# One order of steps, one assignment of PSUM banks and one set of filler matmuls replaced by another

## The chip, the cores and the metric

The kernel runs on 1 core of one Trainium2 chip. The time is that of the device in microseconds (us) for one execution of the whole program. Three executions of the kernel before took 936.84, 939.72 and 940.72 us; their median is 939.72. The engines are PE (TensorE, matmuls), DVE (VectorE), ACT (ScalarE), POOL (GpSimd) and SP (SyncE, which here only issues transfers). Each engine takes its instructions strictly in the order in which the program lists them, and engines wait for each other by semaphores.

## The reference

Eight sequences of 256 rows by 128 features pass through four layers. Each layer adds a gated cross-attention (16 heads of 8 features, keys and values from a context of 256 rows) and a gated feed-forward part, each of a normalised x:

```python
x = x + jnp.tanh(g_xattn[0]) * _L0_xattn_ref(_layernorm(x, axis=-1), ctx_1024, ctx_1024, ...)
x = x + jnp.tanh(g_ffn[0]) * _L0_ffn_ref(_layernorm(x, axis=-1), L0_ffn_w_router, L0_ffn_w_block)
...
x = x + jnp.tanh(g_ffn[3]) * _L3_ffn_ref(_layernorm(x, axis=-1), L3_ffn_weight, L3_ffn_bias)
```

In layer 2 the attention is causal. In layer 3 only the 51 queries of the highest mean normalised score attend (a top-k per head); the others give zero. The feed-forward parts are: layer 0, a matrix and gelu for the top 192 rows; layer 1, eight experts with top 2 and a shared expert; layer 2, eight experts of hidden size 512 with top 2 and a shared one; layer 3, a product of operands that are rounded to a six-bit grid in blocks of 32.

## The kernel before, in words

The work of each sequence (called batch b, 0 to 7) is written out in `stream_steps` (L109) as a list of steps (step, b, layer l, part). Four batches at a time have their own tiles in SBUF (s = b % 4). The steps that matter here:

- stats and norm: mean and variance on DVE, then POOL's power L724 and scaling L731 into h.
- turn: PE transposes h (L1003), ACT copies it to hT (L830).
- keys, query: one product on PE (L1073, L1106), two copies by ACT (L861, L866), a split into three bf16 terms on POOL (L714, L717, L719), and transfers by SP into k_st and q_st.
- maxima: PE makes scores into two neighbouring banks (L1023), DVE takes their maxima over the keys (L1639). max_parts and max_turn bring them, transposed (L1147, L830 and a transfer), into q_st.
- attend and weigh: PE makes the scores transposed (L1045) into two banks, ACT takes the exponential (L899), PE multiplies by the values (L1059).
- heads, heads_turn, project: transposes (L1166), division on DVE (L1658, L1667), transpose, product (L1010).
- The experts of layer 2 are computed per pair of batches on gathered rows: scatter (POOL L764), fetch, turn_in (L1260), weights (POOL L776), rows_hidden (L1266, ACT L965), rows_out (L1276, DVE L1751), keep (a transfer to y_rows), collect (POOL issues four gathers L783 per batch), join (DVE L1757).
- key_rows, key_unit, key_mean, query_rows, choose: the selection of layer 3, with POOL's power L806 and PE's L1093.
- quantise: the six-bit rounding of layer 3, on DVE (L1307 to L1329) and POOL (L801).

Three tables set the order and the places:

- `TURNS_TAKEN` (L165) is a string of 2410 digits. Digit i names the batch whose next step comes i-th. The resulting `SCHEDULE` is one global order, and each of the five engines walks through it and issues its part of each step. So the table fixes the order of all queues at once.
- `BANKS_TAKEN` (L262) is a string of 1821 digits. PSUM has 8 banks, and each step that takes banks takes the next digits, in the order of the schedule. `bank_holders` (L322) finds for each take who read that bank last, and PE waits for that read (`wait_bank`, L989). Maxima and heads take two neighbouring banks.
- `SCRATCH` (L286) puts filler matmuls ahead of named steps on PE: n products of the tile zeros with itself, 128x512 bf16, into the bank that the step is about to take (`scratch`, L993, in the trace L997). Nobody reads the result. `VALUES_SCRATCH` (L294) puts seven more into the first keys step. Eight fillers at L975 start the kernel.

The tables hold numbers alone; no planner runs in the kernel.

## Time and profile before

| | before |
|---|---|
| median of 3 | 939.72 us |
| the profiled execution | 939.72 us, span 938.0 |
| granted clock of TensorE over the span | 0.961 |
| PE busy | 827.9 us (88%), 7627 instructions |
| DVE busy | 701.4 us (75%) |
| POOL busy | 596.0 us (64%) |
| ACT busy | 587.1 us (63%) |

An engine's busy time is the time in which at least one of its instructions runs. The granted clock is the share of 2.4 GHz that TensorE had; 0.50 is its lower level, 1.2 GHz. The chain of waits is followed back from the last instruction, at each step to what released it.

### The profile page before, as it was taken

The page shows a single profiled execution, that of the slowest core. Times are in us where ns is not written, and L with a number is a line of the kernel's source. Part 1 is how long each engine was busy: PE and PEld are TensorE (multiplying, and loading weights), DVE is VectorE, ACT ScalarE, POOL GpSimd, SP SyncE. Part 2 cuts the span into 40 slices and gives each one's busy share as a digit, 9 for nine tenths or more (in the row PEclk, how much of TensorE's full clock was granted, in tenths as well). Part 3 has the DMA queues.
Part 4 walks back from the last instruction along what each step waited for, and adds up shares of the span by engine and source line. Part 5 has one row for each costly group of instructions (what it writes and reads, how often), then busy time and mean ns, then how long its engine had stood idle before and what let it go on. Part 6 is the DMA issues. An engine that isn't in the chain of part 4 may idle for free.

```text
span 938.0 us, 21784 instructions
## 1 busy us (share of the span) xinstructions
PE 827.9 (88%) x7627; PEld 525.7 (56%) x7627; DVE 701.4 (75%) x2168; ACT 587.1 (63%) x1454; POOL 596.0 (64%) x751
## 2 busy tenths in 40 slices
PE   8698899989889769997897899989999985797796
PEld 4244358845679425693344357646577954593333
DVE  7997978975752579668999998888683515746997
ACT  2586786567767436762784587776776674268180
POOL 6437548869677785667556537465878658755634
PEclk9898999999999978999999999999999998999698
DMA  5523433221121211223102121111112111311100
GB/s 137 137 77 109 122 105 91 70 64 41 46 67 33 74 35 28 70 64 82 31 21 58 42 54 39 34 36 37 28 45 66 42 49 40 88 36 41 28 4 23
DMA packets 89578, 53.90 MB, mean 57 GB/s; under 512 B 10103, under 2 KB 86416, under 8 KB 89472
## 3 DMA queue, kind: packets, MB, share of 16 engines
q1 hardware_dynamic: 82608, 40.27, 16.2%
q0 software_dynamic: 4272, 10.98, 4.1%
q10 hardware_dynamic: 2592, 1.26, 0.5%
q8 instruction: 63, 1.03, 0.5%
q14 instruction: 43, 0.35, 0.1%
HBM read 17.15 MB, written 9.04 MB: 28 GB/s over the span
## 4 chain that ended last, share of the span: by engine, by line
PE 38%; DVE 24%; POOL 16%; ACT 7%; issue 7%; DMA 5%; SPq 1%; POOLq 0%; DVEq 0%; ACTq 0%
DVE mx L1639 11%; PE banks L1059 5%; PE banks L1266 4%; PE banks L1276 4%; PE banks L1195 4%; POOL h L731 3%; ACT probs L899 3%; PE banks L1023 3%; POOL probs L783 3%; PE banks L1045 3%; PE banks L1010 3%; POOL x_rows L764 2%; PE banks L1003 2%; PE banks L1205 2%; POOL rn L806 2%
## 5 line engine op out<-in xcount | busy, mean ns | idle before, releaser
L1639 DVE TENSOR_REDUCE mx<-banks 128x4 f32<-128x1024 f32 (+1 forms) x240 | 282.9, 1214 | 17.5 <-PE banks L1023 14.1
L899 ACT ACTIVATE probs<-banks 128x512 f32<-128x512 f32 (+1 forms) x512 | 258.3, 587 | 54.8 <-PE banks L1045 53.1
L1059 PE MATMUL banks<-probs,v_aug 128*9 128x256 f32 (+1 forms) x2048 | 151.0, 374 | 16.4 <-ACT probs L899 7.2
L1023 PE MATMUL banks<-k_st,q_st 64*128 64x256 bf16 (+1 forms) x1024 | 93.3, 279 | 32.5 <-DVE mx L1639 14.5
L724 POOL TENSOR_TENSOR rstd<-veps,mhalf 128x2 f32<-128x2 f32 x64 | 46.5, 728 | 105.0 <-DVE veps L1586 104.2
L830 ACT ACTIVATE hT<-banks 128x256 f32<-128x256 f32 (+1 forms) x128 | 47.9, 383 | 102.7 <-PE banks L1003 85.1
L1045 PE MATMUL banks<-q_st,k_st 64*128 64x256 bf16 (+1 forms) x1024 | 93.9, 268 | 6.8 <-DMA q_st<-mT 3.5
L731 POOL TENSOR_SCALAR h<-xs,mv,rstd 128x128 f32<-128x128 f32 x112 | 91.7, 824 | 5.9
L806 POOL TENSOR_TENSOR rn<-ss,mhalf 128x32 f32<-128x32 f32 x16 | 88.0, 5501 | 10.3 <-DVE ss L1373 10.3
L714 POOL TENSOR_TENSOR resid<-resid,parts 128x256 f32<-128x256 f32 x64 | 42.9, 670 | 62.2 <-ACT resid L866 61.8
L1023 PEld LDWEIGHTS banks<-k_st,q_st 64*128 64x128 bf16 x1024 | 36.0, 96 | 82.1 <-DVE mx L1639 23.8
L1195 PE MATMUL banks<-hT,fc_sb 128*128 128x256 f32 x320 | 78.2, 389 | 0.0
L1045 PEld LDWEIGHTS banks<-q_st,k_st 64*128 64x128 bf16 x1024 | 33.5, 94 | 76.0 <-issue 29.5
L1059 PEld LDWEIGHTS banks<-probs,v_aug 128*9 128x9 f32 x2048 | 33.1, 89 | 73.8 <-ACT probs L899 28.4
L756 POOL TENSOR_TENSOR xs<-xs,raw 128x256 f32<-128x256 f32 x72 | 52.5, 730 | 25.8 <-ACT raw L940 23.0
L1276 PE MATMUL banks<-wall,probs 128*128 x480 | 64.2, 277 | 1.0 <-ACT probs L965 1.0
L790 POOL TENSOR_SCALAR_AFFINE_SELECT probs<-probs 128x512 f32<-128x512 f32 x64 | 40.5, 647 | 37.9 <-ACT probs L899 37.8
L1195 PEld LDWEIGHTS banks<-hT,fc_sb 128*128 128x128 f32 x320 | 58.9, 193 | 8.9 <-issue 1.1
L1751 DVE COPY raw<-banks 128x128 f32<-128x128 f32 x60 | 17.0, 288 | 61.6 <-PE banks L1276 61.5
L1276 PEld LDWEIGHTS banks<-wall,probs 128*128 128x128 f32 x480 | 58.5, 192 | 2.9 <-issue 2.7
L861 ACT ACTIVATE parts<-banks,bcol 128x256 bf16<-128x256 f32 x64 | 30.3, 474 | 43.5 <-PE banks L1073 20.9
L997 PE MATMUL banks<-zeros 128*128 128x512 bf16 x214 | 56.1, 409 | 0.0
(232 smaller groups left out, 1774.5 us busy)
## 6 DMA issues: line engine op xcount, KB each, us to landing
k_st<-parts SPq DMA_DIRECT2D x192, 64.0 KB, 2.1
q_st<-parts SPq DMA_DIRECT2D x186, 64.0 KB, 2.1
wall<-in_w POOLq DMA_DIRECT2D x16, 256.0 KB, 3.5
y_rows<-raw SPq DMA_DIRECT2D x28, 128.0 KB, 2.0
raw<-x_rows SPq DMA_DIRECT2D x12, 256.0 KB, 3.6
x_rows<-zeros SPq DMA_DIRECT2D x2, 960.0 KB, 6.6
fc_sb<-in_fc POOLq DMA_DIRECT2D x6, 256.0 KB, 4.1
x_in<-in_x SPq DMA_DIRECT2D x8, 128.0 KB, 3.8
```

The source lines that it names most:

```text
L731: ins = nc.gpsimd.tensor_scalar(h[s][:, r, :], (x_in if l == 0 else xs)[s][:, r, :], mv[s][:, r, 0:1], rstd[s][:, r:r + 1], ALU.subtract, ...
L756: nc.gpsimd.tensor_tensor(xs[s][:, :, :].rearrange("p t d -> p (t d)"), xs[s][:, :, :].rearrange("p t d -> p (t d)"), raw[s][:, n % OUT_RI ...
L806: nc.gpsimd.tensor_tensor(rn[s][:, :], ss[s][:, :], mhalf[:, :], ALU.pow)\
L830: nc.scalar.activation(dst, src, func).then_inc(sems["b_read"], 1)
L899: nc.scalar.activation(probs[s][:, part % UNIT_RING, 2 * a:2 * a + 2, 0:n], b_bank(w, a + 1)[:, 0:2 * n].rearrange("p (j q) -> p j q", j=2 ...
L997: nc.tensor.matmul((a_bank if kind == "a" else b_bank)(w, 1).rearrange("p (h q) -> p h q", h=2), zeros[:, 0:P], zeros_twice, start=True, s ...
L1023: ins = nc.tensor.matmul(a_bank(w, a + 1)[:, i * keys:(i + 1) * keys], head_rows(q_st, s, a, hp0 + i, r * P, P), head_rows(k_st, s, a, hp0 ...
L1045: ins = nc.tensor.matmul(b_bank(w, a + 1)[:, j * n:(j + 1) * n], head_rows(k_st, s, a, 2 * g + j, t * P, P), head_rows(q_st, s, a, 2 * g + ...
L1059: ins = nc.tensor.matmul(c_bank(b, l, u // 4)[VW * i:VW * i + VR, g % 2, q0:ROWS], v_aug[s][:, t, 4 * g + i, :], probs[s][:, u % UNIT_RING ...
L1195: ins = nc.tensor.matmul(a_bank(w, k + 1)[:, a * ROWS:(a + 1) * ROWS], fc1_sb[:, 2 * part + k, a, :], hT[s][:, :], start=True, stop=True)
L1276: ins = nc.tensor.matmul(a_bank(w, 1)[:, 0:D], rows_mid(b, part)[:, c, :], second[:, c * D:(c + 1) * D], start=c == 0, stop=c == HC - 1)
L1639: nc.vector.tensor_reduce(mx[s][:, r, :, hp0:hp0 + n], banks[:, first:first + 2, :].rearrange("p a (n k) -> p a n k", n=n), AX.X, ALU.max) ...
```

## The change

All three tables are replaced; the steps, the engines' instructions for each step and all sizes stay. Of the tables a line or two stands here:

```diff
 TURNS_TAKEN = """
-0003020312103121100122002000000001110103101101312132010002100010112103020202220222003100311011312031
...
+0001023002122010310312130000030010020011011101123010110020011002100130120200202321022031110132221011
...
 BANKS_TAKEN = """
-1023546016724350167234015623016745231067450201673452301672345670134570163745260123456012364503612703
...
+1022010123546740420456723145126741245671244567123450167302450126452167042351674512674512346750167013
...
 SCRATCH = {
-    ("query", 0, 0, 0): 7, ("turn", 1, 0, 0): 19, ("query", 2, 0, 0): 3, ("max_turn", 0, 0, 0): 4,
-    ("attend", 0, 1, 0): 4, ("attend", 1, 2, 0): 2, ("attend", 3, 2, 0): 10, ("maxima", 0, 3, 0): 2,
-    ("attend", 0, 3, 0): 10, ("maxima", 5, 0, 0): 18, ("turn", 2, 3, 0): 9, ("attend", 4, 0, 0): 7,
-    ("turn", 6, 0, 0): 3, ("max_turn", 4, 1, 0): 21, ("attend", 4, 1, 0): 7, ("attend", 7, 2, 0): 5,
-    ("turn", 7, 6, 0): 3, ("maxima", 4, 3, 0): 14, ("turn_in", 7, 2, 0): 11, ("turn", 6, 3, 0): 4,
-    ("max_turn", 6, 3, 0): 3, ("attend", 6, 3, 0): 2, ("attend", 7, 3, 0): 4, ("heads_turn", 7, 3, 0): 3,
-    ("turn", 5, 7, 0): 32}
+    ("maxima", 1, 0, 0): 3, ("maxima", 0, 3, 0): 4, ("attend", 4, 0, 0): 5, ("maxima", 5, 3, 0): 5,
+    ("turn", 4, 7, 0): 22}
 VALUES_SCRATCH = 7
```

The tables of fillers sum to 207 before and 39 after. Since the new SCRATCH is five lines shorter, each line of the functions below it is numbered five lower: L1023 becomes L1018, and so on.

What it moves is shown at three places. The number behind a tile's name is the slot of its batch. First PE near the start of the kernel, from the product for the first values on. Before:

```order
L1010 MATMUL banks<-wvo,cT0 128x128 x2
L1003 MATMUL banks<-ident,h0 128x128 x2
L997 MATMUL banks<-zeros 128x512 x7
L1106 MATMUL banks<-hT0,wqk 128x256
L1073 MATMUL banks<-cT1,wqk 128x256
L1010 MATMUL banks<-wvo,cT1 128x128 x2
L997 MATMUL banks<-zeros 128x512 x19
L1003 MATMUL banks<-ident,h1 128x128 x2
L1023 MATMUL banks<-k_st0,q_st0 128x256 x8
L1106 MATMUL banks<-hT1,wqk 128x256
```

After:

```order
L1005 MATMUL banks<-wvo,cT0 128x128 x2
L998 MATMUL banks<-ident,h0 128x128 x2
L1101 MATMUL banks<-hT0,wqk 128x256
L1068 MATMUL banks<-cT2,wqk 128x256
L1005 MATMUL banks<-wvo,cT2 128x128 x2
L1018 MATMUL banks<-k_st0,q_st0 128x256 x8
L1068 MATMUL banks<-cT1,wqk 128x256
L1005 MATMUL banks<-wvo,cT1 128x128 x2
L1018 MATMUL banks<-k_st0,q_st0 128x256 x4
L998 MATMUL banks<-ident,h1 128x128 x2
```

Two blocks of fillers (7 and 19) are gone, batch 2's context products come ahead of batch 1's, and batch 0's maxima come ahead of batch 1's products and transposes.

Second, PE where batches 4 and 5 (slots 0 and 1) begin and batch 2 (slot 2) ends its experts. Before:

```order
L1023 MATMUL banks<-k_st0,q_st0 128x256 x8
L997 MATMUL banks<-zeros 128x512 x18
L1023 MATMUL banks<-k_st1,q_st1 128x256 x12
L997 MATMUL banks<-zeros 128x512 x9
L1003 MATMUL banks<-ident,h2 128x128 x2
L1023 MATMUL banks<-k_st1,q_st1 128x256 x4
L1147 MATMUL banks<-mask_b,m_parts0 32x128 x2
L1106 MATMUL banks<-hT2,wqk 128x256
L997 MATMUL banks<-zeros 128x512 x7
L1045 MATMUL banks<-q_st0,k_st0 128x256 x4
```

After:

```order
L1018 MATMUL banks<-k_st0,q_st0 128x256 x4
L1215 MATMUL banks<-b2_sb,resid2 128x128 x2
L1018 MATMUL banks<-k_st0,q_st0 128x256 x16
L1018 MATMUL banks<-k_st1,q_st1 128x256 x4
L1142 MATMUL banks<-mask_b,m_parts0 32x128 x2
L1018 MATMUL banks<-k_st1,q_st1 128x256 x12
L992 MATMUL banks<-zeros 128x512 x5
L1040 MATMUL banks<-q_st0,k_st0 128x256 x8
L998 MATMUL banks<-ident,h2 128x128 x2
L1101 MATMUL banks<-hT2,wqk 128x256
```

Blocks of 18, 9 and 7 fillers are gone and one of 5 is there. The turn of the maxima of slot 0 stands ahead of most maxima of slot 1, and batch 2's transpose (h2) comes behind batch 4's first attend.

Third, POOL at the same time, where the gathers of the expert rows of batches 2 and 3 are issued (L783, L778 after). Before:

```order
L719 TENSOR_TENSOR parts0<-resid1,parts0 128x256
L783 DMA probs2<-y_rows1,goes_to1 128x128 x4
L714 TENSOR_TENSOR resid1<-resid1,parts0 128x256
L717 CAST parts0<-resid1 128x256
L719 TENSOR_TENSOR parts0<-resid1,parts0 128x256
L783 DMA probs3<-y_rows1,goes_to1 128x128 x4
L724 TENSOR_TENSOR rstd2<-veps2,mhalf 128x2
L731 TENSOR_SCALAR h2<-xs2,mv2,rstd2 128x128 x2
L745 TENSOR_TENSOR xs0<-x_in0,gbo 128x256
```

After:

```order
L714 TENSOR_TENSOR parts0<-resid1,parts0 128x256
L709 TENSOR_TENSOR resid1<-resid1,parts0 128x256
L712 CAST parts0<-resid1 128x256
L714 TENSOR_TENSOR parts0<-resid1,parts0 128x256
L778 DMA probs2<-y_rows1,goes_to1 128x128 x4
L740 TENSOR_TENSOR xs0<-x_in0,gbo 128x256
L778 DMA probs3<-y_rows1,goes_to1 128x128 x4
L719 TENSOR_TENSOR rstd2<-veps2,mhalf 128x2
L726 TENSOR_SCALAR h2<-xs2,mv2,rstd2 128x128 x2
```

The query split of slot 1 (three rows from resid1) stood between the two groups of four gathers and stands ahead of both now. The addition into xs0 stood behind the norm of slot 2 and stands between the gathers now.

## Rows read from the trace of the kernel before

**Rows 1.** The page: busy time of each engine, and the chain by engine.

```profile
PE 827.9 (88%) x7627; PEld 525.7 (56%) x7627; DVE 701.4 (75%) x2168; ACT 587.1 (63%) x1454; POOL 596.0 (64%) x751
...
PE 38%; DVE 24%; POOL 16%; ACT 7%; issue 7%; DMA 5%; SPq 1%; POOLq 0%; DVEq 0%; ACTq 0%
```

**Rows 2.** Busy time by stretch: us, length, engines with instructions, granted clock, DMA.

```profile
29.50:36.30 6.80, 5.72 (x29) 3.03 (x30) 6.80 (x12) 2.21 (x8) 2.15 (x4) 0.50 0.34 88
326.40:336.70 10.30, 9.21 (x70) 2.68 (x68) 2.86 (x14) 5.27 (x14) 7.03 (x11) 0.50 0.15 40
432.20:445.00 12.80, 10.17 (x67) 4.64 (x67) 11.30 (x28) 3.02 (x6) 9.39 (x14) 1.00 0.22 57
445.00:469.00 24.00, 20.55 (x244) 8.00 (x240) 23.88 (x33) 17.75 (x38) 13.11 (x11) 1.00 0.13 33
562.00:726.00 164.00, 156.47 (x1497) 107.92 (x1496) 122.47 (x385) 119.41 (x308) 114.62 (x154) 1.00 0.15 41
```

**Rows 3.** The chain of waits at the gathers of batches 2 and 3.

```profile
423.49 3.13 DMA y_rows<-raw
...
430.82 0.94 POOL probs L783
...
431.79 0.69 POOL resid L714
...
432.53 0.40 POOL parts L717
...
433.01 0.67 POOL parts L719
...
433.83 0.98 POOL probs L783
```

**Rows 4.** Groups of instructions: line, engine, tiles, count | busy us, mean ns | idle before.

```profile
L1639 DVE TENSOR_REDUCE mx<-banks 128x4 f32<-128x1024 f32 (+1 forms) x240 | 282.9, 1214 | 17.5 <-PE banks L1023 14.1 <-PE banks L1031 2.8
L899 ACT ACTIVATE probs<-banks 128x512 f32<-128x512 f32 (+1 forms) x512 | 258.3, 587 | 54.8 <-PE banks L1045 53.1
...
L997 PE MATMUL banks<-zeros 128*128 128x512 bf16 x214 | 56.1, 409 | 0.0
...
L745 POOL TENSOR_TENSOR xs<-xs,gbo 128x256 f32<-128x256 f32 x32 | 23.5, 736 | 0.7
```

**Rows 5.** Who PE waited for: us in sum, times, longest.

```profile
PE banks L1023 <- DVE mx L1639: 14.5, 19, 1.5
...
PE banks L1093 <- DVE raw L1567: 8.2, 1, 8.2
PE banks L1059 <- ACT probs L899: 7.2, 14, 1.2
...
PE banks L1023 <- ACT probs L899: 1.7, 4, 0.5
```

**Rows 6.** The chain of waits: all its pieces of filler matmuls, start and length.

```profile
6.62 2.75 PE banks L997 x7
...
10.04 1.51 PE banks L997 x7
...
332.95 0.96 PE banks L997 x2
...
784.94 1.28 PE banks L997 x3
...
887.68 1.40 PE banks L997 x3
...
892.38 0.89 PE banks L997 x2
```

**Rows 7.** PE's timeline at two blocks of fillers, idle time before in brackets.

```profile
431.24 4.54 PE L997 MATMUL banks<-zeros 128*128 128x512 bf16 x18
436.72 0.83 PE L1023 MATMUL banks<-k_st,q_st 64*128 64x256 bf16 x12 [0.94 <-DMA q_st<-parts]
437.49 2.12 PE L997 MATMUL banks<-zeros 128*128 128x512 bf16 x9
441.06 0.44 PE L1003 MATMUL banks<-ident,h 128*128 128x128 f32 x2 [1.45 <-POOL h L731]
...
918.78 7.07 PE L997 MATMUL banks<-zeros 128*128 128x512 bf16 x32
927.73 0.66 PE L1003 MATMUL banks<-ident,h 128*128 128x128 f32 x4 [1.88 <-POOL h L801]
```

84 lines of the change are left out of this document (42 added, 42 removed).

## The prediction

> **What bounds the kernel now.** I read the page first, then the chain of waits, then the stretches and the timeline of PE. The page says two things [rows 1]: PE is busy for 827.9 of 938.0 us and DVE for 701.4, and the chain that ended last runs through PE for 38%, DVE for 24%, POOL for 16%, ACT for 7%. So no single engine sets the end. The stages alternate: in the expert and attention mix of 562 to 726 us PE is busy for 156.47 of 164.00 us, while in the maxima stage of 445 to 469 us DVE is busy for 23.88 of 24.00 [rows 2]. The profiled execution took 939.72 us, which is also the median of the three; its span is 938.0, so 1.7 us lie around the span. The sum below starts at 939.72.
>
> An edit of three tables touches none of the work. What I compared is therefore the three things the tables decide: which filler matmuls (zeros into an unused bank) PE issues, which PSUM bank each result takes, and in which order the steps stand.
>
> **Order.** Both schedules hold the same 2410 steps. I counted for each hand-over how much PE work stands between producer and user. It is nearly alike: steps with PE work between a query and its first maxima 9 in the median before and 9 after (mean 10.0 and 9.4), between the last maxima and their turn 6 and 6 (8.2 and 7.9), between an attend and its weigh 4 and 4 (4.9 and 5.0). Batches enter at the same steps within about 25 of 2410 (the batch pairs change over at steps 1034 and 1052 before, 1010 and 1050 after), and behind the last batch's heads the tail of DVE work is the same length. So I take the order as neutral on the whole, but look at one place that stands on the chain. At 427 to 438 us POOL issues the gathers of two batches (L783, about 0.95 us each, four per batch), with the split of a query (L714, L717, L719) between the two fours: 431.79 to 433.68 on the chain [rows 3]. Behind the change the split stands ahead of the first four, where POOL waits for the y_rows transfer anyway (3.13 us from 423.49 [rows 3]), and an addition L745 (23.5 us over 32, 0.74 each [rows 4]) stands between the fours. That is 1.89 off the path and 0.74 on it: **-1.2 us**. The split is hidden only if the transfer lands after it; if not, the gain is zero. Other moves of this kind I cannot price one by one. I bound them by what moves of such size cost where they bite: the longest single wait of PE is 8.2 us at L1093, for a chain through the gathers and POOL's L806 [rows 5]. A new order could add one such wait or remove this one, so the order is worth -8 to +8 us, and I take its middle.
>
> **Fillers.** Before, 7 + 207 = 214 fillers stand at L997, 56.1 us of PE in sum, 0.26 each [rows 4]. After, 7 + 39 = 46 remain: 168 fewer, or 44 us less PE work. Little of it is on the path. The chain holds six blocks: 2.75, 1.51, 0.96, 1.28, 1.40 and 0.89 us [rows 6]. The first is the block of seven that stays. The others sum to 6.04: **-6.0 us**. The rest runs in waits that remain without it. Behind the 18 and 9 at 431 and 437 us PE still waits 0.94 us for the transfer into q_st and 1.45 for h, and behind the 32 at 918.78 it waits 1.88 us for the quantised rows [rows 7]; take such a block out and the same data comes last. Of the new blocks, 22 stand in the same tail, and 3, 4, 5 and 5 at four other places; the 4 stand where 2 stood on the chain. Their cost lies between 0 and 17 x 0.26 = 4.4 us; I take the four alone: **+1.0 us**.
>
> **Clock.** Before, the granted clock falls at times to 0.50 of 2.4 GHz, which is 1.2 GHz; two such stretches stand in [rows 2]. From 432.2 to 445 us it is 1.00, with 34 fillers in it, and stays 1.00 to 469 us [rows 2]. Two of the three blocks there take 4.54 and 2.12 us [rows 7]; without them PE is idle for most of the 12.8 us, and I expect the clock to fall there, and likewise behind the 19 at 13 us, the 21 and 7 near 514, the 14 at 795 and the 11 at 809: five places. What one costs has two ends. In 29.5 to 36.3 us at 0.50 DVE is busy for all 6.80 us, so PE's slowness costs nothing; in 326.4 to 336.7 us PE is busy for 9.21 of 10.30 and DVE for 2.86, so about half of PE's time, 4.6 us, is lost [rows 2]. Five places thus cost 0 to 23 us. At three of them maxima follow, the DVE-bound case as from 445 to 469 us, so I stay near the lower end: **+4.0 us**.
>
> The Trainium skill ("TensorE: Matmul & The Clock Gate", the table on loop structure and throughput drops) advises against idle gaps between bursts of matmuls, since the clock then falls to 1.2 GHz. That speaks against this change. By that rule all five places would cost their upper end and the total would be 19 us later than in my sum, an estimate from the page; by the rows most of it lies under DVE.
>
> **Banks.** This is the largest term and the least certain. A bank may be written again when its last reader is through. I counted in the tables, for each of the 1813 reuses, how many steps with PE work lie between the last read's step and the new write. At most one lies between in 38 cases before and in 250 after; at most two in 154 and 617. Where twelve takes in a row spread over 7.7 different banks on average, they now spread over 6.6, at times over three or four. PE waits in order, so when the reader (ACT's exp of 0.59 us, DVE's maximum of 1.21 us [rows 4]) is a little late, all of PE stands. Before, such waits are few: L1023 waits for L899 four times, 1.7 us in sum, 0.43 each, and 19 times for L1639, 14.5 us, 0.76 each [rows 5]. Many of the 212 new close reuses stand behind a wait for data which is as long (a query that waits for its hT anyway), so their price is zero at the lower end. At the upper end each costs the 0.43: 91 us of PE, of which the chain's PE share of 0.38 gives 35 us. I take one in four, 53 x 0.43 = 22.8 us of PE, and 0.38 of it on the path: **+8.7 us**.
>
> **Sum.** 939.7 - 1.2 - 6.0 + 1.0 + 4.0 + 8.7 = 946.2. I say 946.
>
> **Rivals.** (A) The close reuses are all behind other waits and the clock holds: both terms zero. Then 939.7 - 1.2 - 6.0 + 1.0 = 933.5, and with an order that removes part of the 8.2 us wait down to 925. For it: the tight banks stand mostly in stages where PE waits for ACT anyway (L1059 waits 7.2 us for the same exp [rows 5]). Against it: the stretch of 562 to 726 us, in which PE has 7.5 us of idle time in 164 and no slack to hide one.
> (B) Partial: a few of the close reuses bite, the clock falls in one or two places under DVE, and the 6 us of fillers pay for it. 935.0 to 944.4.
> (C) Slower, and by the clock: four or five new stretches at 1.2 GHz fall into PE-bound work, 4.6 us each, with the bank term on top: 946 + 14 = 960. It decides where PE's busy share behind the fallen clock is above DVE's, as at 326 to 336 us.
> (D) That the change does nothing is excluded by the fillers alone: 168 instructions are gone. It could only cancel, which is (B).
>
> **How the numbers follow.** About 0.5% (4.7 us) is what a measurement of this kernel can tell from no change. My forecast, bank waits with some loss of clock, 945 to 956: 0.31, and with (C), above 956, 0.09, slower is 0.40. (B) 0.27. (A) 0.33, of which 0.07 lies below 925. Likeliest single case is the forecast, 946. The range leaves out the lowest 0.1 and the highest 0.1: 926 to 960. Both signs hold much of the chance; the forecast's own range is 945 to 956.
>
> **What would show it.** Fillers: L997 x46, busy time near 12 us, and PE's busy time down by some 44 us less what a lower clock gives back. Banks: in the waits of PE, more and longer waits of L1023 and L1045 (numbered five lower after the change) for DVE's maxima and ACT's exp, and new waits of the expert lines for ACT or DVE; their sum up by over 15 us. Clock: the granted clock of the whole span below 0.96, and 0.50 somewhere in the twenty microseconds behind batch 4's first maxima. Gathers: no split between the two fours. The forecast is wrong if PE's bank waits stay at before's sum, or if they rise and the chain of waits goes past them through DVE and POOL. It is wrong in the other direction if one transfer or one POOL step lands ahead of a blocked PE for several microseconds, which no count of mine would see.

## The result, and the profile after

| | before | after |
|---|---|---|
| median, us | 939.07 (4 runs) | 965.61 (4 runs) |
| range, us | 936.84 to 940.72 | 964.21 to 967.19 |
| ratio | | 1.0285, 95% interval 1.0254 to 1.0315 |
| profiled execution, us | 939.72 | 965.06 |
| its span, us | 938.0 | 963.2 |
| granted clock, mean | 0.96 | 0.920 |

The change costs 26.5 us. I had forecast 946, with a range of 926 to 960, so the direction was right and the size 19.4 us too low. The ratio of run e11 in the table of runs, 1.0173, is pulled up by one execution of 965.53 us in a slower state of the chip; its other three took 950.38 to 952.85 us, 1.0125 by their mean.

The page of after, busy time of each engine and the chain of waits by engine, against [rows 1]:

```profile
PE 817.5 (85%) x7459; PEld 517.4 (54%) x7459; DVE 700.8 (73%) x2168; ACT 586.8 (61%) x1454; POOL 596.6 (62%) x751
...
PE 34%; DVE 13%; POOL 10%; ACT 7%; issue 5%; DMA 2%; SPq 1%; POOLq 0%; ACTq 0%
```

The work of DVE, ACT and POOL is what it was. PE issues 168 matmuls fewer and is busy for only 10.4 us less. The shares of the chain sum to 72% here and to 101% before, so this chain is incomplete and its shares are not compared with before's. The groups of after by line, where [rows 4] has those of before:

```profile
L1634 DVE TENSOR_REDUCE mx<-banks 128x4 f32<-128x1024 f32 (+1 forms) x240 | 284.6, 1215 | 27.5 <-PE banks L1018 22.3 <-PE banks L1026 4.3
L894 ACT ACTIVATE probs<-banks 128x512 f32<-128x512 f32 (+1 forms) x512 | 258.6, 588 | 64.9 <-PE banks L1040 63.7
...
L992 PE MATMUL banks<-zeros 128*128 128x512 bf16 x46 | 15.3, 491 | 4.0 <-ACT hT L825 2.9 <-DVE mx L1634 1.0
```

The fillers give back 56.1 - 15.3 = 40.8 us of PE, so the same other work takes PE some 30 us more. Idle time ahead of DVE's maxima grew from 17.5 to 27.5 us: DVE now waits more for PE, not less. Who PE waited for, in sum, times and longest, against [rows 5]:

```profile
PE banks L1018 <- DMA q_st<-parts: 23.5, 15, 4.7
PE banks L1018 <- DVE mx L1634: 15.7, 23, 2.7
PE banks L1142 <- DVE m_parts L1647: 11.5, 6, 5.6
PE banks L1054 <- POOL probs L785: 11.3, 8, 4.7
...
PE banks L1040 <- DVE mx L1634: 3.6, 4, 2.5
...
PE banks L992 <- ACT hT L825: 2.9, 2, 2.4
...
PE banks L1040 <- ACT probs L894: 2.4, 4, 1.0
...
PE banks L1018 <- ACT probs L894: 1.7, 3, 1.0
```

The same view of before, as far as [rows 5] does not show it:

```profile
PE banks L1023 <- DMA q_st<-parts: 13.0, 13, 3.1
...
PE banks L1059 <- POOL probs L790: 7.0, 10, 1.8
...
PE banks L1147 <- DVE m_parts L1652: 4.2, 7, 1.2
...
PE banks L1045 <- DVE mx L1639: 2.3, 6, 0.7
...
PE banks L1045 <- ACT probs L899: 0.2, 1, 0.2
```

L1018 waits 15.7 us for maxima where L1023 waited 14.5, and 1.7 us for the exp as before. The waits that I had looked for have hardly grown in this view. What has grown is the waits for data: 13.0 to 23.5 us for transfers into q_st, 4.2 to 11.5 for the parts of the maxima, 7.0 to 11.3 for POOL's causal masks. Fillers had covered part of the first two: they are 19.5 and 8.3 us in run e1 below, which has before's order with few fillers. The third is 7.2 us there. The row of L992 is filler blocks that themselves wait. Some of the stretches of after with the granted clock at 0.50 (start and end, length, each engine's busy time with its instructions, granted clock, DMA share, GB/s):

```profile
27.30:44.40 17.10, 12.73 (x81) 4.39 (x81) 14.92 (x26) 7.46 (x22) 6.00 (x10) 0.50 0.34 84
...
436.90:454.00 17.10, 10.96 (x63) 3.40 (x65) 12.66 (x29) 6.14 (x11) 11.62 (x15) 0.50 0.18 47
525.60:539.30 13.70, 6.38 (x52) 2.25 (x48) 13.62 (x34) 3.53 (x7) 8.82 (x12) 0.50 0.14 37
829.40:839.60 10.20, 5.81 (x30) 4.32 (x31) 9.05 (x11) 3.19 (x7) 8.69 (x7) 0.50 0.35 104
901.10:921.60 20.50, 13.95 (x92) 6.51 (x92) 20.33 (x42) 3.94 (x9) 12.48 (x6) 0.50 0.02 6
```

Over the whole span the clock stands at 0.50 for 154 us in 19 stretches, against 72 us in 10 before. With that I split each span in four: real work of PE as if it all ran at 2.4 GHz, the extra that it took at 1.2 GHz (half of the time in which PE did real work at 0.50), the fillers, and the idle time.

| us | span | work at 2.4 GHz | extra at 1.2 GHz | fillers | idle |
|---|---|---|---|---|---|
| before | 938.0 | 749.6 | 24.9 | 53.4 | 110.1 |
| after | 963.2 | 751.3 | 51.2 | 15.1 | 145.7 |

Fillers and idle time together are 163.5 and 160.8 us. In this account the whole loss of 25.2 us is the clock: +26.3 us. That is an account, not yet a cause. The time that fillers no longer take could have been won, and a slower PE also fills time in which it would otherwise have been idle.

Two places of the order. First the gathers of batches 2 and 3, POOL's timeline of after (start, length, idle time before in brackets), against [rows 3]:

```profile
433.08 0.67 POOL L709 TENSOR_TENSOR resid<-resid,parts 128x256 f32<-128x256 f32 x1 [4.15 <-ACT resid L861]
...
434.29 0.67 POOL L714 TENSOR_TENSOR parts<-resid,parts 128x256 bf16<-128x256 f32 x1
435.12 1.11 POOL L778 DMA_INDIRECT probs<-y_rows,goes_to  x1 [0.17 <-issue]
...
440.02 0.73 POOL L740 TENSOR_TENSOR xs<-x_in,gbo 128x256 f32<-128x256 f32 x1
440.91 0.96 POOL L778 DMA_INDIRECT probs<-y_rows,goes_to  x1 [0.16 <-issue]
```

The split stands ahead of both fours, as the order had it. But POOL had idled 4.15 us for the split's own input, from ACT, and the first gather follows the split at once. The last transfer into y_rows, for which that gather waits, landed at 433.61 us, while the split ran from 433.08 to 434.96. The other place is the gathers of batches 0 and 1 in the same view; the two rows of PE (fence behind it) are those that wait for what stands among them:

```profile
317.74 1.25 POOL L785 TENSOR_SCALAR_AFFINE_SELECT probs<-probs 128x512 f32<-128x512 f32 x2 [6.05 <-ACT probs L894]
319.16 1.11 POOL L778 DMA_INDIRECT probs<-y_rows,goes_to  x1 [0.17 <-issue]
...
324.05 1.23 POOL L785 TENSOR_SCALAR_AFFINE_SELECT probs<-probs 128x512 f32<-128x512 f32 x2
325.44 0.94 POOL L778 DMA_INDIRECT probs<-y_rows,goes_to  x1 [0.16 <-issue]
...
330.28 1.22 POOL L785 TENSOR_SCALAR_AFFINE_SELECT probs<-probs 128x512 f32<-128x512 f32 x2
```

```profile
324.74 0.62 PE L1054 MATMUL banks<-probs,v_aug 128*9 128x256 f32 x8 [2.10 <-POOL probs L785]
...
330.97 1.04 PE L1054 MATMUL banks<-probs,v_aug 128*9 128x256 f32 x8 [4.73 <-POOL probs L785]
```

Causal masks of batch 3 (L785) stand among and behind the gathers, and PE stands 2.10 and 4.73 us for them.

Two measures are used below, both worked out from the traces. **Progress** is the end of the k-th of the 32 groups of head turns (L1166), which both orders pass in the same sequence of batches and layers. A **bank wait** is one in which PE stood idle for over 0.1 us and started within 0.2 us of the event by which the last reader of its bank released it; the traces hold the times of these semaphore events. Before has 41 bank waits of 21.3 us in sum, after 104 of 58.1 us. The sums depend on how a release is dated: with the end of the reading instruction as the event, before has 23.7 us, after 61.0, and of the runs below e8 has 45.0 and e9 24.3. So differences of a few us between runs are not read.

### The profile page after: what moved, and what is told of

Same layout as the page of the kernel before. It is cut to its first block, busy times and chain, and to the rows that moved or that the text cites. A ratio compares the mean times of both kernels' runs of the same rounds, so it can differ in the third digit from the quotient of the medians.

```text
span 963.2 us, 21407 instructions
## 1 busy us (share of the span) xinstructions
PE 817.5 (85%) x7459; PEld 517.4 (54%) x7459; DVE 700.8 (73%) x2168; ACT 586.8 (61%) x1454; POOL 596.6 (62%) x751
## 3 DMA queue, kind: packets, MB, share of 16 engines
q1 hardware_dynamic: 82608, 40.27, 15.7%
## 4 chain that ended last, share of the span: by engine, by line
PE 34%; DVE 13%; POOL 10%; ACT 7%; issue 5%; DMA 2%; SPq 1%; POOLq 0%; ACTq 0%
PE banks L1261 5%; DVE mx L1634 5%; PE banks L1054 5%; PE banks L1271 5%; ACT probs L894 4%; PE banks L1190 4%; PE banks L1040 3%; PE banks L1018 2%; POOL probs L778 2%; PE banks L1161 2%; DMA q_st<-parts 2%; PE banks L1005 1%; SPq L600 1%; POOL x_rows L759 1%; POOL h L726 1%
## 5 line engine op out<-in xcount | busy, mean ns | idle before, releaser
L1634 DVE TENSOR_REDUCE mx<-banks 128x4 f32<-128x1024 f32 (+1 forms) x240 | 284.6, 1215 | 27.5 <-PE banks L1018 22.3
L1054 PE MATMUL banks<-probs,v_aug 128*9 128x256 f32 (+1 forms) x2048 | 156.2, 388 | 16.4 <-POOL probs L785 11.3
L1018 PE MATMUL banks<-k_st,q_st 64*128 64x256 bf16 (+1 forms) x1024 | 97.2, 289 | 47.2 <-DMA q_st<-parts 23.5
L1040 PE MATMUL banks<-q_st,k_st 64*128 64x256 bf16 (+1 forms) x1024 | 98.6, 278 | 11.2 <-DVE mx L1634 3.6
L1018 PEld LDWEIGHTS banks<-k_st,q_st 64*128 64x128 bf16 x1024 | 36.6, 99 | 100.9 <-DMA q_st<-parts 33.5
L1190 PE MATMUL banks<-hT,fc_sb 128*128 128x256 f32 x320 | 80.5, 395 | 0.1
L751 POOL TENSOR_TENSOR xs<-xs,raw 128x256 f32<-128x256 f32 x72 | 52.8, 733 | 20.2 <-ACT raw L935 18.3
L785 POOL TENSOR_SCALAR_AFFINE_SELECT probs<-probs 128x512 f32<-128x512 f32 x64 | 40.2, 640 | 40.3 <-ACT probs L894 39.8
L1746 DVE COPY raw<-banks 128x128 f32<-128x128 f32 x60 | 17.3, 289 | 56.1 <-PE banks L1271 55.9
L1761 DVE SCALAR_TENSOR_TENSOR probs<-probs,banks 128x256 f32<-128x256 f32 x80 | 31.7, 415 | 34.7 <-ACT probs L923 34.6
```

What stands on the lines that cost most here:

```text
L751: nc.gpsimd.tensor_tensor(xs[s][:, :, :].rearrange("p t d -> p (t d)"), xs[s][:, :, :].rearrange("p t d -> p (t d)"), raw[s][:, n % OUT_RI ...
L1018: ins = nc.tensor.matmul(a_bank(w, a + 1)[:, i * keys:(i + 1) * keys], head_rows(q_st, s, a, hp0 + i, r * P, P), head_rows(k_st, s, a, hp0 ...
L1040: ins = nc.tensor.matmul(b_bank(w, a + 1)[:, j * n:(j + 1) * n], head_rows(k_st, s, a, 2 * g + j, t * P, P), head_rows(q_st, s, a, 2 * g + ...
L1054: ins = nc.tensor.matmul(c_bank(b, l, u // 4)[VW * i:VW * i + VR, g % 2, q0:ROWS], v_aug[s][:, t, 4 * g + i, :], probs[s][:, u % UNIT_RING ...
L1190: ins = nc.tensor.matmul(a_bank(w, k + 1)[:, a * ROWS:(a + 1) * ROWS], fc1_sb[:, 2 * part + k, a, :], hT[s][:, :], start=True, stop=True)
L1634: nc.vector.tensor_reduce(mx[s][:, r, :, hp0:hp0 + n], banks[:, first:first + 2, :].rearrange("p a (n k) -> p a n k", n=n), AX.X, ALU.max) ...
```

## The experiments

Times are medians. Before was run again beside each group of runs, and the ratio is to that one on the same chip, with its interval; it comes from means and need not equal the quotient of two medians. The columns "order" and "banks" name the kernel whose table stands there, or the rule by which it was written; "timed" means that each result takes the bank released longest ago by the measured times of an earlier trace. "Fillers" counts those issued. The last three columns are the account and the measure just described, in us.

| run | order | banks | fillers | us | ratio, 95% | extra at 1.2 GHz | fillers + idle | bank waits |
|---|---|---|---|---|---|---|---|---|
| before | before | before | 214 | 939.07 | 1 | 24.9 | 163.5 | 21.3 |
| e7 | before | before | 7 | 950.61 | 1.0128 (1.0073 to 1.0184) | 56.9 | 146.3 | 19.8 |
| e1 | before | before | 46 | 954.40 | 1.0139 (1.0096 to 1.0181) | 49.8 | 156.2 | 24.1 |
| e8 | before | spread | 214 | 963.73 | 1.0249 (1.0205 to 1.0294) | 33.4 | 179.8 | 37.7 |
| e12 | before | timed | 271 | 943.35 | 1.0046 (1.0020 to 1.0071) | 17.2 | 173.0 | 20.2 |
| after | after | after | 46 | 965.61 | 1.0285 (1.0254 to 1.0315) | 51.2 | 160.8 | 58.1 |
| e2 | after | after | 214 | 986.20 | 1.0464 (1.0418 to 1.0509) | 33.5 | 198.6 | 67.5 |
| e5 | after | after | 205 | 987.65 | 1.0513 (1.0480 to 1.0546) | 30.1 | 199.2 | 74.7 |
| e9 | after | timed | 46 | 962.42 | 1.0208 (1.0129 to 1.0287) | 56.9 | 158.8 | 19.6 |
| e10 | after | timed | 205 | 960.48 | 1.0183 (1.0100 to 1.0265) | 34.4 | 173.4 | 25.7 |
| e11 | after | timed | 252 | 952.75 | 1.0173 (1.0092 to 1.0254) | 21.6 | 175.4 | 27.9 |

In all these runs the work at 2.4 GHz comes out between 744.0 and 754.0 us. It should be the same in all, since the work is; so the account is good to some 10 us, and smaller differences between its columns are not read by themselves.

### Fillers: e1, e7, e2

e1 is before with after's table of fillers, e7 with none but the seven of VALUES_SCRATCH, e2 is after with before's table.

```diff
 SCRATCH = {
-    ("query", 0, 0, 0): 7, ("turn", 1, 0, 0): 19, ("query", 2, 0, 0): 3, ("max_turn", 0, 0, 0): 4,
...
-    ("turn", 5, 7, 0): 32}
+    ("maxima", 1, 0, 0): 3, ("maxima", 0, 3, 0): 4, ("attend", 4, 0, 0): 5, ("maxima", 5, 3, 0): 5,
+    ("turn", 4, 7, 0): 22}
```

```diff
-SCRATCH = {
...
+SCRATCH = {}
```

> The kernel before (its order and its banks) with the fillers of the changed one: 46 at L997 in place of 214. Clock theory (the 26.5 us come from the missing fillers, through TensorE's clock): 955 to 966 us, granted clock 0.92 to 0.94. Bank theory (PE stands at banks reused too soon): the fillers are worth little, 933 to 943 us. Order theory (the new sequence of steps lets one stage wait for another): 933 to 943 us too. The recorded sum had fillers and clock together at -1 us, so 938.

> The kernel before with none of the 207 fillers of its table; the seven in the first step stay. In e1 the 22 at the very end stand behind a wait of 8.8 us and delay the last transposes by some 4.7 us. Clock theory: 947 to 953 us (941.3 plus 13 of e1, less about 4), granted clock about 0.92. If all of e1's loss is in the missing fillers and none in the misplaced block: 953 to 956 us.

> The changed kernel with the fillers of the one before, ahead of the same named steps: 214 in place of 46. Clock theory: most of the loss comes back, 940 to 950 us, granted clock 0.95 to 0.96. Bank theory and order theory: 962 to 970 us, since the fillers only take PE's time; a few us more are possible, as the blocks were sized for the gaps of another order.

e1 took 954.40 us against 941.26 for before beside it, a loss of 13.1, just under the 955 to 966 of the clock theory. e7 took 950.61 against 940.06, a loss of 10.6, inside its 947 to 953. The trace of e1 shows the exchange: 37.9 us of fillers go, 30.6 us of idle time and 24.9 us of extra at 1.2 GHz come (the work at 2.4 GHz, which should stay, comes out 3.5 us lower). By progress e1 loses 1.5 us up to the first group, 3.9 between the 18th and 19th (where 28 fillers were), 4.6 between the 28th and 29th, and 4.7 behind the last. The last of these is no missing filler but a misplaced one. PE's timeline of e1, then the same place in e7:

```profile
937.11 0.69 PE L1003 MATMUL banks<-ident,h 128*128 128x128 f32 x2 [8.79 <-POOL h L801]
937.59 7.11 PE L997 MATMUL banks<-zeros 128*128 128x512 bf16 x22
944.53 0.38 PE L1003 MATMUL banks<-ident,h 128*128 128x128 f32 x2
```

```profile
936.43 1.12 PE L1003 MATMUL banks<-ident,h 128*128 128x128 f32 x4 [8.78 <-POOL h L801]
```

The wait of 8.79 us is what before spends there on 7.07 us of fillers and 1.88 us of wait [rows 7]: the same data came last. What e1 has more is after's block of 22, which in before's order falls between two transposes that were ready. e7 has no such block, and from the last group to the end it takes 22.2 us, against 21.8 in before, 22.0 in after and 26.5 in e1. So the fillers that before has are worth some 10 us, by e7, and about 4.7 of e1's 13.1 us are the new block at a place that it was not made for.

In the stretch between the 18th and 19th group DVE was busy throughout while the clock stood at 0.50 (the stretch of e1, in the columns above):

```profile
522.20:532.40 10.20, 6.83 (x58) 2.27 (x58) 10.00 (x29) 3.97 (x8) 4.83 (x7) 0.50 0.03 8
```

But e2 says that before's fillers can't just be put back: with before's table after got 20.6 us slower, outside the range of every theory.

### Banks by order: e3, e8, e4

e3 is after and e8 before with a table in which each result takes the bank that was read longest ago, counted in steps; e4 is before with close reuses as frequent as in after, drawn at random. Only the digits of BANKS_TAKEN change (the first line of e8's and e4's table).

```diff
 BANKS_TAKEN = """
-1023546016724350167234015623016745231067450201673452301672345670134570163745260123456012364503612703
+0123456012374560123745012367450123674501236745012673401526730142530172345067123456127345612374501623
...
```

```diff
 BANKS_TAKEN = """
-1023546016724350167234015623016745231067450201673452301672345670134570163745260123456012364503612703
+0101010122310123401245012356670134562734120534676125067013424520164506742156023467450367425603267013
...
```

> The changed kernel with new banks: each result goes into the bank whose last read lies furthest back, so that at most one step with PE work lies between read and new write in 5 cases in place of about 250. Order and fillers as in the changed kernel. Bank theory: 940 to 950 us. Clock theory: 958 to 966 us. Order theory: 962 to 966 us. The recorded sum has 8.7 us in this term, so 957.

> The kernel before with banks by the rule of e3 (the bank whose last read lies furthest back in the order). It tells whether e3's loss of 17 us is the rule's or the changed order's. If the rule is bad in itself, since it picks banks whose reader DVE is still behind: 950 to 960 us. If only the changed order needs close reuse: 939 to 944 us.

> The kernel before with its banks drawn so that they are reused as soon as in the changed kernel (at most one step with PE work between in about 256 cases, at most two in about 696); order and fillers as before. Unlike the table of the changed kernel, these draws know nothing of when a bank will be free, so they are an upper bound for close reuse. Bank theory: 955 to 975 us. Clock theory and order theory: 939 to 948 us.

Spreading made both kernels slower, 982.20 us for e3 (ratio 1.0436, 1.0387 to 1.0484) and 963.73 for e8; e3 lies outside every theory's range and e8 a little above its own. So the distance in steps, on which my bank term rested, is not what matters. In e8 the bank waits rose from 21.3 to 37.7 us although only 4 reuses have at most one step between, against 38 in before. Nine tenths of e8's bank waits are for banks that DVE reads, and its maximum takes 1.21 us; that a bank stays busy past many short steps is how I read this.

The sum of the bank waits does not give the time either: in e3 it fell from 58.1 to 41.0 us while the time rose by 16.6. Split by the reader of the bank (dated by the reader's end), the waits behind DVE are 17.1 us in before, 29.5 in after, 49.1 in e3, 41.4 in e8 and 17.1 in e9 below; those behind ACT are 6.6, 31.5, 4.5, 3.6 and 7.3. Both spread tables added 20 to 24 us behind DVE and cost 17 and 24 us, while e9 took away 24 us behind ACT and 12 behind DVE and gained little. A wait behind DVE thus seems to cost far more than one behind ACT; no run tested that by itself. e4 at 1146.39 us (ratio 1.2144, 178.0 us of bank waits), far above its 955 to 975, shows only that the price has no small upper end.

### Fitted fillers and the banks that they wait for: e5, e10

e5 is after with 198 fillers in 25 places, chosen by PE's own long waits in after. e10 has the same fillers and a new table of banks, below.

```diff
 SCRATCH = {
-    ("maxima", 1, 0, 0): 3, ("maxima", 0, 3, 0): 4, ("attend", 4, 0, 0): 5, ("maxima", 5, 3, 0): 5,
-    ("turn", 4, 7, 0): 22}
+    ("maxima", 0, 0, 0): 18, ("maxima", 1, 0, 0): 3, ("maxima", 2, 0, 0): 4, ("maxima", 0, 2, 0): 3,
...
+    ("maxima", 3, 3, 0): 8, ("max_turn", 4, 1, 0): 23, ("attend", 4, 1, 0): 2, ("maxima", 7, 0, 0): 3,
...
```

> The changed kernel (its order and banks) with fillers fitted to its own idle time: 198 in 25 blocks ahead of steps for which PE waits over about 0.9 us in its trace, each block a little shorter than that wait. If the missing fillers cost the changed kernel what they cost the one before (e1 against before: 13 us, the clock), 950 to 956 us and a granted clock of 0.95 or more. If the clock is not what they are worth: 963 to 968 us.

> After with the 198 fillers of the earlier run in the same 25 places, which took 987.7 us, and with a table of banks written by the same rule as in e9, from that run's own trace. By its semaphore events the fillers themselves stood waiting for 28.6 us for the bank that they overwrite (their step's own bank), where before's fillers waited for nothing, and all bank waits were 74.7 us. Theory K: the fillers now start when TensorE falls idle, their wait falls under 8 us, the clock rises from 0.935 to 0.95 or more, and the time is 935 to 950: 37 to 53 us less than with the same fillers and after's own banks, and under e9. Rival L (after's order leaves no slack, so that fillers of any kind push the work behind them): 965 or more, at least 5 us above e9.

e5 took 987.65 us; neither theory had it. PE's timeline of e5 at the block of 23 shows why:

```profile
537.04 6.96 PE L997 MATMUL banks<-zeros 128*128 128x512 bf16 x23 [4.58 <-DVE mx L1639]
543.93 0.28 PE L1147 MATMUL banks<-mask_b,m_parts 128*32 128x128 bf16 x2
```

A filler writes the bank that its step takes next, so it must wait for that bank's last reader. Here PE stood idle for 4.58 us, the very wait that the block was to fill, and then ran 6.96 us of zeros; the real work behind them started with no further wait. In sum e5's fillers waited 28.6 us for their banks and e2's 20.0; before's waited for nothing. In e10 the same block, in the same view:

```profile
523.71 6.22 PE L997 MATMUL banks<-zeros 128*128 128x512 bf16 x23
529.86 0.29 PE L1147 MATMUL banks<-mask_b,m_parts 128*32 128x128 bf16 x2
```

No idle time before it. The fillers' waits fell to 5.6 us and the time to 960.48, 27 us less than e5 with identical fillers and order. So it is after's table of banks that makes these fillers harmful. The ranges of both theories (935 to 950, and 965 or more) were missed all the same, and the fillers, which now mostly start on time, gain only 2 us over e9, which is inside the noise. They were placed by after's waits and not by those of e9; placed by e9's they gain 9.7 us in e11 below.

### Banks by time: e9

e9 is after with banks by measured time alone.

```diff
 BANKS_TAKEN = """
-1022010123546740420456723145126741245671244567123450167302450126452167042351674512674512346750167013
+0112016734506720152346701534671204567012346745307125634075126754231756402317650123675012673504312456
...
```

> After, its order and its 5 filler blocks kept; only the table of PSUM banks is written anew: each group of matmuls takes the bank whose last reader, by the semaphore events in the trace of after, had released it longest before TensorE got there (a search over the whole order, adjacent pairs kept). Worked out of the semaphore events of the traces so far: TensorE stood at its next group with the bank still being read for 21.3 us (41 waits) in before, 58.1 us (104 waits) in after, 37.7 (64) in before with banks spread by order, 41.0 (71) in after with banks spread by order. Theory K (the table of banks is what the change lost, and the order of steps is as good as before's): those waits fall from 58 to 20 to 25 us and the time falls by 10 to 20 us, to 945 to 956, at or under before with the same few fillers (954.4). Rival L (the order is what lost it, and the bank waits stand where another wait would end a moment later): the bank waits fall as well, but waits on maxima, probabilities and transfers take their place; 960 to 968, within 5 us of after (965.6).

The bank waits fell from 58.1 us (104) to 19.6 (36), as both theories had it, and the time by 3 us, to 962.42. Its ratio lies 0.8% below that of after, which is 7 us, but the intervals overlap: the gain is 3 or 7 us by the two estimates and not clear of the noise. The time lies in rival L's range. Who PE waited for in e9:

```profile
PE banks L1018 <- DMA q_st<-parts: 28.6, 17, 4.7
PE banks L1142 <- DVE m_parts L1647: 13.5, 7, 5.2
PE banks L1054 <- POOL probs L785: 13.4, 11, 4.0
PE banks L1018 <- DVE mx L1634: 12.8, 19, 1.7
PE banks L998 <- POOL h L726: 12.6, 14, 3.0
```

The waits for transfers into q_st rose from 23.5 to 28.6 us and those for POOL's h from 5.5 to 12.6: where a bank no longer holds PE, data does, a moment later.

### The order, with all else fitted to it: e11, e12

e11 is after and e12 before, each with banks timed and fillers placed by the same rule from its own run with few fillers (e9 and e1). The edit of e11:

```diff
 SCRATCH = {
-    ("maxima", 1, 0, 0): 3, ("maxima", 0, 3, 0): 4, ("attend", 4, 0, 0): 5, ("maxima", 5, 3, 0): 5,
-    ("turn", 4, 7, 0): 22}
+    ("maxima", 1, 0, 0): 3, ("maxima", 0, 3, 0): 4, ("attend", 4, 0, 0): 5, ("maxima", 5, 3, 0): 5,
+    ("turn", 4, 7, 0): 22, ("maxima", 0, 0, 0): 19, ("max_turn", 0, 0, 0): 7, ("maxima", 2, 0, 0): 11,
...
+    ("turn", 6, 3, 0): 8, ("maxima", 7, 3, 0): 14, ("max_turn", 6, 3, 0): 6, ("attend", 6, 3, 0): 7}
...
-                    scratch("a" if step in ("maxima", "heads", "project", "affine3") else "b", SCRATCH[step, b, l, part])
+                    scratch("a" if step in ("maxima", "heads", "project", "affine3", "key_mean") else "b", SCRATCH[step, b, l, part])
```

> After's order with a table of banks written from e9's semaphore events, and with fillers placed by one rule: its 5 blocks stay, and every wait of TensorE of 1.3 us or more in e9 (19 of them, those ahead of a weighing left out) gets one filler for each 0.25 us of the wait, 245 fillers in 24 places. It is the pair of e12, which has before's order and the same two rules applied to the trace of before with few fillers. Together they ask what the order of steps alone costs, once banks and fillers are fitted to each order in the same way. Theory N (the order costs something by itself, as 962.4 against 954.4 with few fillers would have it): 953 to 962, and at least 8 us above e12. Theory M (the orders are worth the same, and what still parts e10's 960.5 from before's 939.6 is how well the fillers fit): 943 to 953, within 5 us of e12.

> Before's order with a table of banks written from the semaphore events of the run with before's order and few fillers (954.4 us), and with fillers by the same rule as in e11: every wait of 1.3 us or more in that run gets one for each 0.25 us, 264 fillers in 24 places. Before's own two tables are thrown away. Theory N: 936 to 946, as good as before's own tables, and at least 8 us below e11. Theory M: within 5 us of e11, wherever both stand; if both stand at 950 or more, before's own tables are better fitted than one pass of this rule gives.

952.75 and 943.35 us. Theory N holds: treated alike, after's order is 9.4 us slower by the medians, 7.4 by the means without e11's longest execution and 11.9 by the ratios; the intervals do not overlap. With few fillers e9 is 8.0 us above e1 and 11.8 above e7. Of these e1 carries the misplaced block of 22, which costs after's order nothing, and e7 scatters over 10 us. So the order costs 7 to 12 us. Of the 7.4 us between the profiled executions of e11 and e12, 4.4 are extra at 1.2 GHz: in part the order, too, costs by way of the clock. The refit has also taken 12.9 us off after.

### Where the order loses it: e6, e13 to e16

e6 was made early: after with the gathers, the joins and the statistics of batch 1 behind the norm of batch 0; PE's order is kept.

```diff
 TURNS_TAKEN = """
...
-2131131211211111112111331111332133121121231111131311111323202022333301232320032312312031330331310231
+2131131211211111112111331111332133121121231111131311111323202022333302323200323232013330331111310231
...
```

> The changed kernel with one move: batch 1's four gathers and its joins stand behind batch 0's norm, so that POOL masks batch 3's causal scores (L785) before them. PE's order, banks and fillers are untouched. The theory that POOL's order at this place costs the changed kernel most of the 6 us that it loses to e1 between 236 and 391 us: the wait of 4.7 us of L1054 for L785 is gone, 959 to 962 us. If those waits are covered elsewhere (the next stage waits for the gathered rows all the same): 964 to 967 us.

969.25 us, 3.6 more than after and above both ranges, so that theory fell. POOL's timeline of e6, and the row of PE that waits for it:

```profile
332.37 1.10 POOL L778 DMA_INDIRECT probs<-y_rows,goes_to  x1 [0.18 <-issue]
...
337.24 1.23 POOL L785 TENSOR_SCALAR_AFFINE_SELECT probs<-probs 128x512 f32<-128x512 f32 x2
```

```profile
337.94 1.47 PE L1054 MATMUL banks<-probs,v_aug 128*9 128x256 f32 x16 [4.66 <-POOL probs L785]
```

The gathers moved 7 us back and the wait of 4.7 us moved with them: the next masks of batch 3 now stand behind them.

e13 to e16 exchange a stretch of the order between e11 and e12. Within the stretch the steps stand as the other kernel ranks them; each batch keeps its own sequence. The stretch has 422 and 408 steps in e13 and e14, 78 and 83 in e15 and e16; the other two tables are made to fit.

Here are the first changed lines of e13 (against e11) and of e15 (against e11):

```diff
 TURNS_TAKEN = """
...
-2112101110003330103131310223300101113113212303013002102022003101113103211133010311300100111001000101
+2112101110003330103131310223300101113113212303013002222100001300000213333101131000113101101021132003
...
```

```diff
 TURNS_TAKEN = """
...
-2131131211211111112111331111332133121121231111131311111323202022333301232320032312312031330331310231
+2131131211211111112111331111332133121121231111111111122022203100230103012303333221123133320013303310
...
```

> The refitted version of after (e11, 952.8 us) with the order of one stretch exchanged: its 422 steps between 236 and 395 us stand in the order that before gives them, the rest as in after; banks by the same rule from both traces, the fillers of the stretch from e12. Theory P (the order's cost sits in this stretch, where e11 falls from 3 us ahead to 8 us behind e12): 941 to 947. Rival Q (it is spread over the kernel, and what is lost in one stretch is found again or lost anyway in the next): 950 to 957.

> The other direction of e13: the refitted version of before (e12, 943.4 us) with its 408 steps between 235 and 387 us in after's order. Theory P: 949 to 955. Rival Q: 942 to 947.

> The refitted version of after (e11) with only the 78 steps between 306 and 342 us in before's order: both fours of gathers of batches 0 and 1 and the norm of batch 0 now stand ahead of batch 3's attention steps, so that no mask of batch 3 stands among the gathers on GpSimd. Theory R (the two waits of TensorE for those masks, 2.2 and 4.6 us, are the loss): they go, 944 to 948. Rival S (the stretch is bounded by GpSimd's eight gathers either way, and another wait takes their place): 950 to 956.

> The other direction of e15: the refitted version of before (e12) with its 83 steps between 306 and 345 us in after's order, masks of batch 3 among the gathers. Theory R: 948 to 953, with a wait of 3 us or more for a mask. Rival S: 941 to 946.

| run | us | ratio, 95% | progress lost in the stretch (10th to 14th group), us |
|---|---|---|---|
| e13 against e11 | 955.32 | 1.0154 (1.0101 to 1.0207) | -5.4 |
| e14 against e12 | 949.32 | 1.0084 (1.0052 to 1.0116) | +9.1 |
| e15 against e11 | 972.45 | 1.0335 (1.0281 to 1.0390) | +16.9 |
| e16 against e12 | 964.03 | 1.0248 (1.0186 to 1.0310) | +21.8 |

e13 gains 5.4 us where before's order was put in, and e14 loses 9.1 where after's was, both in the direction of theory P. e14's time bears it out (+6.0 us by the medians, +3.6 by the ratios). e13's does not: it is 2.6 us above e11 by the medians and 1.8 below it by the ratios, so its sign is open, and it lies in rival Q's range. Its profiled execution is 4.4 us late ahead of the stretch, though nothing but banks differs there, and loses another 8 behind it. The traces add to the doubt: those of e13 and e14 are the slowest executions of their runs (957.56 and 955.67 us), that of e11 the fastest of its run. That most of the order's cost sits between 236 and 395 us is thus likely and not shown.

e15 misses both theories by 16 us or more, e16 by 11 or more. POOL's timeline of e15:

```profile
313.40 0.72 POOL L745 TENSOR_TENSOR xs<-xs,gbo 128x256 f32<-128x256 f32 x1
327.38 1.11 POOL L783 DMA_INDIRECT probs<-y_rows,goes_to  x1 [13.25 <-PE banks L1010]
```

The stretch from 314 to 325 us of e15 (columns as above), a row of PE in it, and the same stretch of e11:

```profile
314.00:325.00 11.00, 9.35 (x50) 8.75 (x51) 1.17 (x4) 2.39 (x9) 0.12 (x1) 0.69 0.17 46
```

```profile
314.26 2.07 PE L1276 MATMUL banks<-wall,probs 128*128 x8 [1.33 <-ACT probs L965]
```

```profile
314.00:325.00 11.00, 6.81 (x74) 3.73 (x70) 2.14 (x14) 8.35 (x17) 8.11 (x10) 1.00 0.18 48
```

The exchange moved batch 3's maxima turn and attends from among the last expert rows to behind the gathers. PE then stood between the expert rows, the clock fell to 0.50 from 314.2 to 321.0 us, the rows took about 2 us each in place of 1, and POOL, whose gathers need the last of them, stood for 13.25 us. In e16 the clock stood at 0.50 from 311.1 to 335.0 us, where e12 has 1.00. So a short splice mixes two orders that don't meet at its ends. What the masks are worth is not shown by it, since the clock moved too.

The waits for the masks themselves follow this stretch of the order. PE waited 10.6 to 13.4 us for them in every run with after's order, and 6.8 to 8.2 in every run with before's except e4, whose banks hold PE elsewhere. With the stretch exchanged they are 6.6 us in e13 and 6.9 in e15, 13.0 in e14 and 10.4 in e16. Those 4 to 5 us are about half of what the order costs, but they are a wait removed and not a time gained: e15 removed them and was slower.

### Before's order once more: e17

e17 has before's order, e12's fillers up to 719 us, before's own behind that, and banks timed from e12's trace. Its table of fillers against that of e12:

```diff
 SCRATCH = {
...
-    ("turn", 2, 7, 0): 6, ("max_turn", 4, 1, 0): 21, ("attend", 4, 1, 0): 7, ("key_mean", 7, 3, 0): 27,
-    ("maxima", 4, 3, 0): 14, ("maxima", 5, 3, 4): 7, ("turn", 6, 3, 0): 7, ("maxima", 7, 3, 0): 12,
-    ("turn", 5, 7, 0): 35}
...
+    ("attend", 4, 1, 0): 7, ("attend", 7, 2, 0): 5, ("turn", 7, 6, 0): 3, ("maxima", 4, 3, 0): 14,
+    ("turn_in", 7, 2, 0): 11, ("turn", 6, 3, 0): 4, ("max_turn", 6, 3, 0): 3, ("attend", 6, 3, 0): 2,
+    ("attend", 7, 3, 0): 4, ("heads_turn", 7, 3, 0): 3, ("turn", 5, 7, 0): 32}
```

> Before's order; the fillers of e12 (fitted to the waits of the run with few fillers) up to 719 us, before's own fillers behind that point, and a table of banks written from e12's semaphore events. Against e12 the block of 27 fillers ahead of batch 7's key means at 777 us is gone and so is one of 7; 11 ahead of its turns and some small ones come in. If what one pass of the rule lacks is only that stretch (e12 is 0.9 us ahead of before at 719 us and 4.2 us behind at 873 us): 936 to 940, at or a little under before. If each part is tuned to the other's timing and does not carry over: 942 to 950.

943.25 us, ratio 1.0056 (1.0031 to 1.0080): no better than e12, and 4.6 us slower than before. No version here beats before.

## Why the prediction was wrong, by its own steps

- **Clock, +4.0 us: the step that failed most.** I had priced the removed fillers, with all that they save, at -6.0 + 4.0 = -2.0 us; e7 has +10.6. If the -6.0 is granted, the clock term measured +16.6 in place of +4.0, which is 12.6 of the 19.4 us that I lay too low. The mechanism was right: in after the clock fell to 0.50 at four of the five places that I named (from 17, 437, 526 and 829 us on). At the fifth, the maxima at 820 us, it stood at 1.00 until 829. The extra at 1.2 GHz grew by 26.3 us in after and by 32.0 in e7. The price was off because I took places where DVE is busy as free, from one stretch of [rows 2]. In e1 DVE is busy for 10.00 of the 10.20 us from 522.2 on, and e1 still loses 3.9 us at that place. A busy DVE does not show that PE's slowness is free, since DVE also works on what PE brought late; that last is my reading and was not run by itself. My upper end of 23 us was nearer than my choice.
- **Idle gaps, the rule that I had weighed.** The clock stood at 0.50 in 10 stretches before and in 19 after. The Trainium skill ("TensorE: Matmul & The Clock Gate", section "Why this matters for your kernels") warns against idle gaps of PE between bursts of matmuls because the clock then falls. The trace agrees. With each of the five places at its upper end from my rows, 23 us, the total would have been 965. That the measured 965.6 is so near is chance: the clock term measured 16.6, and that sum has nothing for the order.
- **Old fillers off the chain, -6.0.** Right in sign. In e7 fillers and idle time fall by 17.2 us in sum, but part of this is idle time that the slower PE filled, so the term can't be read alone. That the same data comes last behind a removed block held at the tail: from the product ahead of it to the transpose of L1003 it takes 8.8 us in before, e1 and e7 alike.
- **New fillers, +1.0.** In after the tail takes 22.0 us, 0.2 more than before, so the block of 22 costs nothing there. In before's order it costs about 4.7 us (e1).
- **Banks, +8.7.** The sign was right and both factors were wrong. PE's bank waits rose by 36.8 us, not 22.8. Of the 38.5 us that e9 took away, 3 or 7 us reached the end, a share of 0.1 to 0.2 instead of 0.38, and zero is not excluded. Counting steps was the wrong measure, as e8 shows. I also expected to see it in the waits of L1023 and L1045; in that view they wait 23.4 us for maxima and exp against 18.7, and the rest of the 104 short waits is spread over many lines.
- **Order, neutral: wrong by 7 to 12 us.** That is at or beyond the 8 us by which I had bounded it, from the longest single wait of PE. My warning that a POOL step could land ahead of a blocked PE was borne out at 317 to 331 us (2.10 and 4.73 us). I called it "the other direction", which was a slip: it makes the kernel slower. How much of the cost those masks are is open; e6 argues against a simple cure.
- **Gathers, -1.2: did not come.** I had said that the gain is zero unless the transfer lands after the split. It landed at 433.61 us, inside the split, which had started late for want of ACT's result. So about 0.5 of the 1.89 us was hidden, and with the addition of 0.73 us between the fours the term was about +0.2.
- **Rivals.** (C), slower by the clock, with 0.09, was the nearest; it had the clock at more than it measured and no term for the order. (A) and (B) failed because the clock did not hold.

In sum: some 10.6 us for fillers and clock (e7), 7 to 12 for the order (e11 against e12, e9 against e1 and e7), 3 or 7 for the banks (e9). That makes 21 to 30 for the 26.5 measured. But before, e7, e9 and after form one chain of runs whose steps sum to the whole whatever the causes, so that the sum comes out confirms little. The shares also hold for this sequence alone: in after's order with after's banks, before's fillers cost 20.6 us instead of gaining 10 (e2).

## What to carry to other kernels

Price a removed filler block by what the clock does behind it, and don't call a slower PE free because the engine that it feeds is busy. Look whether a filler's output bank is free at the moment when PE falls idle; here fillers that had to wait for it cost 27 us more than the same ones with banks chosen by time. Three tables that were fitted to one another (order, banks, fillers) can't be exchanged one at a time: put the one rebuilt from measured times beside it before judging it, as 987.7 us became 960.5 here with nothing but banks.

## What the runs showed that I had not expected

- Taking away 38.5 us of waits of the busiest engine gained 3 or 7 us (e9), which is not clear of the noise. In most places a wait for data took the place of the wait for a bank.
- The total at the low clock fell with the number of fillers in both orders: 143 to 164 us in four runs with 7 or 46 fillers (e1, e7, after, e9), 105 to 129 in after's order with some 200, 74 and 46 in the two refitted ones. Banks can undo it: 195 us in e4 with 214 fillers.
- One pass of a simple rule (one filler per 0.25 us of every wait over 1.3 us, banks by release time) came within 0.5% of before's time, from a trace with few fillers (e12).
